# Identity products in the long waits of TensorE, and a new order at the start of the last feed-forward stage, in a fused audio-tower block on eight cores

### Which function is being tuned?

```python
h = relu(windows_of_5_frames(x) @ W.T + b)             # 128 x 121 x 128
h = (h - mean) * rsqrt(var + 1e-5) * gamma + beta      # mean, var over all sequences and frames
h = h + mla(layernorm(h))       # 8 heads, low-rank q and kv with layernorms, rotary part, causal softmax
x = layernorm(h)
gated = softmax(keys(x) @ expert_queries.T / sqrt(128)), top 2 of 8 kept and normed
for e in range(8):                                     # every expert is computed for every token
    qkv = x @ Wqkv[e].T + bqkv[e]
    x1 = layernorm(x + attention(qkv) @ Wo[e].T + bo[e]) * g1[e] + be1[e]
    y = gelu(gelu(x1 @ W1[e].T + bf1[e]) @ W2[e].T + bf2[e])   # 128 -> 512 -> 128
    out += gated[:, :, e] * (layernorm(x1 + y) * g2[e] + be2[e])
h = h + out
```

### What was edited?

It has two parts. The first puts 60 products into `first()` on TensorE, in seven groups, each ahead of a wait (the third ahead of `a_catT`, the fourth behind it). Each is identity by identity, 128x128 stationary and 256 columns wide, float32, into a PSUM bank that nobody reads before it is overwritten: 9, 9, 8, 2, 12, 9 and 11 of them. They wait for nothing of their own, and have nothing that waits for them. Ahead of the last eleven stands a wait for `max_done` of the latent attention. The second part concerns the last turn alone. The two calls `more(E, 1)` and `more(E, 3)` are gone from behind the attention stage. The eighth expert's output projection now stands between up(0, 1) and up(0, 2), its transposes behind the whole of expert 0 in the feed-forward stage (into bank 6 instead of 5), and ScalarE's `x1_out` of the eighth expert behind expert 0's copies. The wait of TensorE for the eighth slice of `x1T` moves to the transposes of expert 1's tail.

```diff
+            def idle_turns(count, i):
+                for _ in range(count):
+                    pe.matmul(psum[:, i, 0:2 * D], ident[:, :],
+                              ident[:, :].rearrange("p (o k) -> p o k", o=1).to_broadcast([D, 2, D]),
+                              start=True, stop=True)
             def first():
+                idle_turns(9, 4)
                 a_hbn(0)
+                idle_turns(9, 4)
                 a_z0(0)
                 a_cat(0, 0, 6)
                 a_cat(0, 1, 4)
+                idle_turns(8, 0)
                 a_catT(0)
+                idle_turns(2, 0)
                 pe.wait_ge(catT_out.sem, catT_out.at(0, 1))
...
                 value_bias()
+                idle_turns(12, 0)
                 score_max(0, 0, 0, 0)
...
                 out_proj(0, 0, mla_ctx, "mla_wo", 0, 6)
+                idle_turns(9, 4)
                 a_xT(0, 5)
...
                 proj_k(0, 1, 6)
+                pe.wait_ge(max_done.sem, max_done.at(0, G))
+                idle_turns(11, 0)
                 score_max(0, 1, 0, G)
...
                 weigh(*steps[-1])
-                if not ahead:
-                    more(E, 1)
-                    more(E, 3)
...
+                    if e == 1 and not ahead:
+                        pe.wait_ge(x1T_done.sem, x1T_done.at(q, E))
...
                 for c in range(FC):
+                    if c == 2 and not ahead:
+                        pe.wait_ge(res_done.sem, res_done.at(q, E - 1))
+                        out_proj(q, E, expert_ctx[(E - 1) % 2], "wo", E - 1, 6)
                     up(0, c)
-                pe.wait_ge(x1T_done.sem, x1T_done.at(q, E))
+                pe.wait_ge(x1T_done.sem, x1T_done.at(q, E if ahead else E - 1))
...
+                    if e == 0 and not ahead:
+                        pe.wait_ge(zs_done.sem, zs_done.at(q, E))
+                        to_feature(z_tok, 6, zsT_done)
...
-                if not ahead:
-                    x1_out(E - 1)
...
-                    if e == 0:
-                        act.wait_ge(wo_done.sem, wo_done.at(q, UNITS))
+                    if e == 0 and c < 2:
+                        act.wait_ge(wo_done.sem, wo_done.at(q, UNITS - 1 + c))
...
+                    if e == 0 and not ahead:
+                        x1_out(E - 1, 6)
```

More of the change, by code:

```diff
@@ L981, in turn, with x1_out @@
                 steps = step_list(q, ahead)
-                def x1_out(e):
+                def x1_out(e, i=5):
                     act.wait_ge(zsT_done.sem, zsT_done.at(q, e + 1))
-                    act.activation(x1T[:, e * C:(e + 1) * C], bank(5), ACT.Identity, bias=ecol("be1", e),
+                    act.activation(x1T[:, e * C:(e + 1) * C], bank(i), ACT.Identity, bias=ecol("be1", e),
                                    scale=ecol("g1", e)).then_inc(x1T_done.sem, 1)
```

### What does the profiler show before the change?

The page is one execution under the profiler, slowest core; times in us unless marked ns, Lnnn a source line. Parts: engine busy times, 40 slices in busy tenths (PEclk is TensorE's granted clock), DMA queues, the critical chain, the costliest instruction groups (busy, mean ns, idle before and its releaser), DMA issues.

```text
span 933.7 us, 25265 instructions; the slowest of 8 cores (924.9 to 933.7 us)
## 1 busy us (share of the span) xinstructions
PE 860.3 (92%) x9992; PEld 609.6 (65%) x9992; DVE 544.3 (58%) x1625; ACT 526.5 (56%) x958; POOL 293.9 (31%) x355
## 2 busy tenths in 40 slices
PE   7975667999989999999899999999899999997996
PEld 3432546888875558887775468887755577886453
DVE  3343224876554587775635688766536767655257
ACT  2330336767645566776454667676365677664442
POOL 0001104454410244553301355544112445532011
PEclk9995678999999999999899999999999999999899
DMA  6892304434320042434300324342200434340000
GB/s 145 184 281 96 72 24 106 131 92 105 86 54 1 20 109 76 119 95 109 78 2 1 77 64 127 85 115 74 66 1 17 107 83 109 89 129 2 1 0 11
DMA packets 70931, 73.35 MB, mean 79 GB/s; under 512 B 8214, under 2 KB 67862, under 8 KB 70558
## 3 DMA queue, kind: packets, MB, share of 16 engines
q1 hardware_dynamic: 68690, 70.03, 28.6%
q10 hardware_dynamic: 2124, 1.72, 0.8%
HBM read 16.45 MB, written 0.99 MB: 19 GB/s over the span
## 4 chain that ended last, share of the span: by engine, by line
PE 74%; SPq 8%; DVE 7%; DMA 4%; issue 3%; ACT 3%; ACTq 1%; POOL 1%; POOLq 0%; DVEq 0%
PE psum L742 11%; PE psum L499 11%; PE psum L793 10%; PE psum L451 6%; PE psum L527 6%; PE psum L468 5%; PE psum L478 5%; SPq L356 5%; PE psum L413 5%; PE psum L508 3%; SPq L369 2%; PE psum L540 2%; PE psum L514 2%; PE psum L574 2%; PE psum L522 2%
## 5 line engine op out<-in xcount | busy, mean ns | idle before, releaser
L832 ACT ACTIVATE probs<-psum 121x484 f32<-121x484 f32 x288 | 151.6, 574 | 97.3 <-PE psum L478 96.6
L1131 DVE TENSOR_REDUCE neg_max<-psum 121x8 bf16<-121x968 f32 x144 | 167.3, 1162 | 63.7 <-PE psum L451 37.3
L1429 POOL TENSOR_TENSOR rstd<-veps,minus_half 121x4 f32<-121x4 f32 x64 | 64.6, 1009 | 286.4 <-DVE veps L1115 286.4
L1043 ACT ACTIVATE h1T<-psum,ecols 128x484 f32<-128x484 f32 x128 | 83.9, 663 | 89.0 <-PE psum L742 84.8
L742 PE MATMUL psum<-x1T,w 128*128 128x484 f32 x256 | 125.7, 581 | 0.0
L793 PE MATMUL psum<-h1T,w 128*128 128x484 f32 x256 | 123.6, 570 | 0.0
L451 PEld LDWEIGHTS psum<-k_stack,q_stack 96*121 96x121 bf16 (+1 forms) x1152 | 83.5, 139 | 52.9 <-issue 22.6
L451 PE MATMUL psum<-k_stack,q_stack 96*121 96x121 bf16 (+1 forms) x1152 | 92.6, 225 | 26.4 <-DMA k_stack<-k_part 14.2
L468 PE MATMUL psum<-q_stack,k_stack 96*121 96x121 bf16 (+1 forms) x1152 | 114.1, 223 | 0.0
L478 PE MATMUL psum<-ident_b,neg_max 121*121 121x121 bf16 x1152 | 113.0, 221 | 0.8 <-DVE neg_max L1131 0.8
L478 PEld LDWEIGHTS psum<-ident_b,neg_max 121*121 121x121 bf16 x1152 | 91.6, 137 | 3.3 <-DVE neg_max L1131 1.1
(11 more groups left out here) (141 smaller groups left out, 1328.6 us busy)
## 6 DMA issues: line engine op xcount, KB each, us to landing
q_stack<-q_part SPq DMA_DIRECT2D x216, 121.0 KB, 2.4
k_stack<-k_part SPq DMA_DIRECT2D x204, 121.0 KB, 2.4
x1T<-in_x SPq DMA_DIRECT2D x15, 468.8 KB, 5.9
w<-in_w SPq DMA_DIRECT2D x2, 2048.0 KB, 15.7
k_stack<-k_part ACTq DMA_DIRECT2D x12, 121.0 KB, 3.2
out<-acc SPq DMA_DIRECT2D x3, 242.0 KB
wo<-in_wo SPq DMA_DIRECT2D x1, 512.0 KB, 6.0
bo_rows<-in_bo_rows SPq DMA_DIRECT2D x1, 512.0 KB, 8.8
```

Of the source, the lines that this page charges most:

```text
L832: act.activation(probs[b % 2][0:T, half * C:(half + 1) * C], psum[0:T, 2 + half, 0:C], ACT.Exp, scale=MLA_SCALE if unit == 0 else EXP_SCAL ...
L1043: act.activation(h1T[:, c * C:(c + 1) * C], bank(c), ACT.Gelu, bias=ecol(f"bf1_{c}", e)).then_inc(gelu1_done.sem, 1)
L1131: dve.tensor_reduce(neg_max[b % 2][0:T, :].rearrange("p (a h) -> p a h", a=2), psum[0:T, 0:2, 0:C].rearrange("p a (h k) -> p a h k", h=HG) ...
L1429: pool.tensor_tensor(dst[0:T, 0:m], src[0:T, 0:m], minus_half[0:T, 0:m], ALU.pow).then_inc(rstd_sig.sem, 1)
```

### How fast was the old version?

| | us |
|---|---|
| median of 3 runs | 936.25 (934.8 to 941.69) |
| the profiled execution | 935.92 |
| its span, first to last instruction of core 4, the slowest | 933.7 |
| spans of all eight cores | 924.9 to 933.7 |
| busy on core 4: TensorE / VectorE / ScalarE / GpSimd | 860.3 / 544.3 / 526.5 / 293.9 |
| mean granted clock of TensorE on core 4, as a share of the full clock | 0.954 |

### What happened to the run time?

The edit saved 2.5% of the run time.

The change makes the kernel faster: 915.45 us (median of 4 runs, 912.77 to 931.57) against 935.92 us for the kernel before, run beside it. The ratio is 0.9747, with an interval of 0.9703 to 0.979. In some executions, whatever the kernel, the cores of one half of the chip show a lower clock and take longer (here 931.57 us, with cores 4 to 7 at a clock of 0.96), the ratios leave these out, and where a median and a ratio disagree the ratio counts. The other three took 912.77, 913.73 and 917.18 us. The forecast was 917.5 (911 to 927). The profiled execution took 913.73 us.

What follows compares the result with a forecast made beforehand. The prediction saw TensorE, busy 860.3 of 933.7 us on core 4, losing time to waits and half clock in the opening and the last turn's end. 933.7 - 9.5 - 9.0 + 2.2 gave 917.4, stated as 917.5, range 911 to 927.

Steps and rivals of the forecast that it cites:

- L522 to the rotary products: Opening: transposes, latent projection and norm steps ahead of the rotary products halve at full clock, gaining 0.6, 0.5, 0.6 and 0.9 us.
- rotary products: Opening: at full clock they take 3.3 instead of 6.8 us, gaining 3.4, since VectorE starts on them at once.
- L514 at 131, projections: Opening, ahead of expert 0's scores: 0.5 us from L514 at 131.22 and 1.6 from the projections at 132.95.
- first fill: First nine products, ahead of L522: 0.35 us too long, plus 0.65 deducted for fills starting at half clock.
- latent scores: Opening's latent attention: 2.6 us gained if the clock is still up when they start, 0 if not.
- scores of expert 0: End of the opening: 2.25 us gained if the clock is still up when expert 0's first scores start, 0 if not.
- last turn, less the moved transposes: End of the last turn: second layer starts 4.36 us after L499 instead of 13.94; less 0.57 for transposes, gain 9.0.
- late stretch: First up product of turn 0 to turn 1's; forecast as handover to turn 1, untouched by the change, 2 us either way.
- the rival of 923.5: Opening: clock drops between the fills before the rotary products, losing their 3.4 us; 923.5 us in all, chance 0.2.
- Identity products don't hold the clock: Opening rival: each product runs at 0.90 us and the fills overrun by 17.4 together; 944.3 us, chance 0.04.
- I take half of them, 2.4: Opening: idle rests of 3.7 and 2.1 us behind the groups of twelve and eleven; half of 2.6 and 2.25 us counted.
- the rival in which both rests hold: Opening: clock outlasts both idle rests ahead of the latent and expert 0's scores, gaining 12.6 there; 914.3 us, chance 0.15.

Runs made afterwards that it cites:

- e10: The change with its fifth and seventh groups (12 and 11 products) replaced by 48 and 44 empty TensorE instructions; 918.2 and 916.0 us, ratio 0.9819 to the kernel before.
- e6: The change with its 60 identity products replaced by 240 empty TensorE instructions in the same places; 923.93 us, ratio 0.9865 to the kernel before.
- e4: The change with 4 more products behind the k products, 19 instead of 12 and 15 instead of 11; 915.9 us, ratio 0.9804 to the kernel before.
- e7: The change with the opening's idle rests closed by 512-column products, 14 units in the last group, code length kept; 913.57 us, ratio 0.9749 to the kernel before.
- e3: The kernel before, old order and opening kept, with 3 and 10 identity products in the last turn's two waits; 932.71 us, ratio 0.9951.
- e1: The kernel before with the seven groups of identity products alone, last turn in the old order; 923.54 us, ratio 0.9882.
- e5: The change with 14 empty TensorE instructions ahead of the first transposes; 914.09 us, ratio 0.9758 to the kernel before.
- e8: The change with 18 instead of 9 identity products in the second group; 920.37 us in a single run.
- e9: The kernel before with the last turn's new order and five identity products ahead of turn 1's latent scores, the wrong turn; 927.3 us, ratio 0.9923.
- e2: The kernel before with only the new order of the last turn, no identity products; 927.44 us, ratio 0.991.
- e11: The kernel before with the last turn's new order and five identity products ahead of turn 2's latent scores; 926.25 us, ratio 0.9879.

### Why was the prediction right, and where not?

| step, us | foretold | core 4 | mean of eight cores |
|---|---|---|---|
| L522 to the rotary products: 0.6 + 0.5 + 0.6 + 0.9 | 2.6 | 2.31 | 2.30 |
| rotary products | 3.4 | 3.30 | 2.98 |
| L514 at 131, projections | 2.1 | 1.87 | 1.87 |
| first fill: overrun and start at half clock | -1.0 | -0.1 | none seen |
| latent scores | 1.3 (half of 2.6) | -0.1 | 1.57 |
| scores of expert 0 (from e10) | 1.1 (half of 2.25) | - | none seen |
| last turn, less the moved transposes | 9.0 | 9.2 | 8.6 |
| late stretch | 0, within 2 | 4.3 | 2.9 |

- **The clock holds through the first four fills, and the products fit their waits.** Right. The four steps gained 0.5, 0.4, 0.6 and 0.8 us instead of 0.6, 0.5, 0.6 and 0.9. e6 shows that it takes work on the array to get this, and the windows that the clock is what it holds.
- **The clock drops between the fills, the rival of 923.5.** Wrong. The windows show 1.00 from 61.3 to 86.0 us, with two groups of transposes and the latent projection in between. The Trainium skill (TensorE: Matmul & The Clock Gate, Part 4: PE-mode transpose) says that the full clock doesn't engage for transposes, which don't count as busy in the same way. I had taken from it that the stretches between the fills count as idle and that the clock would be lost; the trace has it at 1.00 on all eight cores. That doesn't tell against what the Trainium skill says: between the second group, which ends at 70.02, and the latent projection at 72.13 lie only 2.1 us, and ahead of expert 0's scores a clock of 1.00 outlasted 1.9 to 2.0 us without any work, on all eight cores. With these steps and no products between them, e6 has a clock of 0.50 from 67 to 86 us on all eight cores, so they don't raise it with such waits around them.
- **Identity products don't hold the clock.** Wrong: nine take 4.05 us, 0.45 each, close to the 0.43 that I worked out from the columns. The sum of this rival was off as well: at 0.90 us each the first group would overrun by 8.1 - 3.5 = 4.6 us and not 2.0, the sixth by 8.1 - 4.6 = 3.5 and not 2.6, and the last by up to 9.9 - 5.8 = 4.1 and not 2.0, which gives about 950 us instead of 944.3.
- **The first fill.** I started it at VectorE's first cast, but it began 0.5 us ahead of the cast (61.37 against 61.88). It overran its tile by 0.06 us (65.44 against 64.85 + 0.53 = 65.38) instead of 0.35. The deduction of 0.65 was for a half clock at the start because the constants come late, and none of the eight cores had one. They were not late before either: on all eight cores the cast of the earlier trace rows stands right behind the last batch statistic, with no idle time, 1.3 us after the last product of the convolution. The end of the convolution, on core 4 before and then with the change:

```profile
59.72 2.61 PE L413 MATMUL psum<-x1T,conv_w 80*128 80x484 f32 x6
```

```profile
59.59 0.98 PE L413 MATMUL psum<-x1T,conv_w 80*128 80x484 f32 x2
```

It ends at 62.33 and at 60.57.
- **"I take half of them, 2.4".** This is the step that failed as it was put. I had rests of 3.7 and 2.1 us, and one price for both. They were 2.0 and 1.9 us: the first wait was 8.1 us instead of 8.9 and its group took 6.05 instead of 5.2, the second was 6.84 as I had it. The clock outlasted both of them, up to the first scores behind (on core 4 it fell within the latent ones, of 0.93 us), but then the two went apart: the latent attention gained 1.6 us (1.9 against e10), while at expert 0 the clock was gone by the second scores on seven of eight cores, and e10 shows nothing that the seventh group brings. I had not looked at the waits of 1.35 to 1.5 us behind the first scores, in which the clock fell at expert 0. They don't bring it down alone: with the rest in front closed and the same waits behind, it was up at the second scores on fifteen of sixteen cores (e4, e7). Together the two brought 1.6 instead of 2.4. I also missed a drop altogether, the one behind the q and k products and the wait at 86 to 88 us. The fifth group started at half clock for it.
- **The last turn.** Right in mechanism and size: 4.32 us from L499 to the second layer where I had 4.36, no wait for ScalarE, and transposes of 0.58. e3 shows what I had only named: nearly 3 of the 9.6 us on core 4 (2.3 of 9.0 in the mean) are the clock that no longer falls in the two waits, and the larger part is that expert 0 doesn't wait for the eighth expert's norm.
- **"I allow 2 us either way for this".** The late stretch was no luck of single cores. It was 2.9 to 3.1 us in the mean in the change, in e1 and in e10, and 2.5 in e5; e7 has 2.0 of it, e4 1.2, e8 0.9, e6 0.6 and e9 0.4, and it is absent in e2 and e3. Near half of it is a transfer that lands earlier, so that the restart comes 1.3 us sooner, and the rest is the clock that this shorter wait leaves up, as e11 shows. Why the transfer lands earlier is not settled. I also named the turn wrongly there, and that mistake cost e9.

In all the mean span of the cores went from 927.95 to 908.51 us, a gain of 19.4, 2.9 of it in the late stretch. So the rest brought 16.5 where I had 18.5; 0.8 of the difference was given back by the first up product of turn 0 (on cores 0 and 6 that stretch is 140 us, on the others 137.5 in the mean). On core 4 the rest brought 23.0 - 4.3 = 18.7, 1.8 of which is an earlier start of L522 (65.44 against 67.29), since the convolution ended that much earlier there; the change does nothing to it. The time is that of the slowest core, and it gained more than the mean because core 4 had been 5.8 us behind the mean before, while the slowest core is 2.6 behind it now. So the closeness of the forecast is in part luck. The median of 915.45 us is 2 us from it and holds the run of 931.57; the profiled execution is 3.8 below it, and the ratio gives 912.2, more than 5 below. This is nearer to the 914.3 of the rival in which both rests hold, though that is not what happened: the foretold steps brought less than I had, and the late stretch and the earlier start on core 4 more than made up for it.

### What carries over to other kernels?

A wait of TensorE as long as those here (4 to 6 us) costs twice: itself, and the steps behind it at half the clock. Where a wait can't be removed, products that nobody reads hold the clock if they are a little shorter than the wait; each one too many costs its own length. Where work of another chain can go into the wait, as in the last turn here, that gives more than filling the wait: 9.6 us against 2.9 on core 4. And look at each fill by itself: two groups of nearly the same size, with the same rest behind them, brought 1.9 us and nothing that shows here.

### What was not expected of the hardware?

- On core 5 with the change, rests of 2.00 and 2.03 us stood ahead of the latent scores and of expert 0's, with 1.35 and 1.36 us behind the first scores. The clock stayed up through the latent attention, and at expert 0 it fell behind the second scores. On core 0, with 2.03 and 1.97 us, it fell in both places: behind the second latent scores (0.63 us long), and ahead of expert 0's second scores (1.05).
- A difference of a microsecond in a transfer decided over another 1.5 us: of 43 cores that restarted by 178.71 us none lost the clock, of 53 later ones 48 did, and with the wait filled none of eight did, at 179.5 to 181.1.
- A 16 KB packet of the instruction queue within a transfer of 121 KB went together with a landing after 3.7 us instead of 2.3. What sets when that packet comes stayed open: 14 more instructions brought it ahead of the transfer's end on one core of eight alone.
- The granted clock can go below 1.00 with TensorE fully busy: in e11 it was 0.81 on all four cores of one half of the chip, seven times each, in stretches of 3.8 to 5.0 us, two of them in the feed-forward stage of turn 0. They brought these cores to the latent scores some 1.5 us later than the others. No other kernel of this study shows it in its profile.
